# A three-stage graph network on one core: nineteen dense tiles instead of eighteen, products over 224 columns, and the packing of edges carried into the last stage

## The chip, the core and the metric

One core of a Trainium2 chip runs the whole kernel. Its engines are TensorE (PE, matrix products; PEld is its weight load), VectorE (DVE), ScalarE (ACT), GpSimd (POOL, which here only issues gathers) and SyncE (SP, which issues the other transfers). Each engine runs its own list of instructions in order, and they meet through semaphores. The metric is the device time in microseconds from the first to the last instruction; lower is better.

## The reference

The reference takes 6,250 nodes with 128 features and 106,250 edges sorted by destination (every node has an edge to itself). It computes, cut to what matters:

```python
h = relu(layernorm(x))
for W, b in ((W1, b1), (W2, b2)):                 # two graph convolutions
    h = h @ W
    h = segment_sum(h[src] * dinv[src] * dinv[dst], dst) + b
x = x + h
h = relu(layernorm(x))
C  = 0.5 * (cos(edge_weight * pi / 5) + 1) * (edge_weight < 5)
Wf = (silu(edge_attr @ mlp_w1 + mlp_b1) @ mlp_w2 + mlp_b2) * C   # one row an edge
agg = segment_sum((h @ lin1_w)[src] * Wf, dst) / count(dst)
x = x + silu(agg @ lin2_w + lin2_b) @ lin_w + lin_b
```

Edges with a weight of 5 or more give nothing in the second half. With these inputs that leaves about a quarter of the edges, called active here.

## The kernel before, in words

Edges stand in 208 groups of 512 (four chunks of 128). Nodes stand in 49 blocks of 128, and all sums over destinations gather in one accumulator in SBUF, acc, features by nodes.

**Passes 1 and 2** are the two graph convolutions. A group is handled in one of two ways. A gathered group has its source rows fetched by GpSimd with four indirect transfers (L1086, one a chunk) into a ring of four slots; TensorE sums them by destination over a window of 64 columns (L2093, twelve bf16 matmuls, since a row is kept as three bf16 parts; L2089 for the first fourteen groups), and VectorE adds the window to acc (L1632). GpSimd may start group n when the sum of group n - 4 is done (L1099). A dense tile replaces the gathers of seven groups that follow one another: a count matrix, nodes by destination columns, is built chunk by chunk on TensorE (L2111, from one-hot matrices that VectorE writes at L1638 and L1641; ScalarE copies it to the tile called adjacency at L1238), and then multiplied with the whole node table, which lies in SBUF as table_parts: 49 blocks by three parts, 147 matmuls of 232 columns (L2156). VectorE adds the product to acc (L1673). Eighteen tiles start at groups 0, 11, 22 and so on. Fourteen are built in pass 1, used there, stored to DRAM in sevenths (kept_tiles) and loaded again in pass 2; four "late" ones are gathered in pass 1, and built and used in pass 2. So pass 1 gathers 110 groups, pass 2 gathers 82.

**Packing** gets the active edges together. For each of the 208 groups, SP loads the edge rows (L817, five buffers edge_in), VectorE writes a selection matrix (pack_select, L1615) and copies three fields beside the edge rows (edge_fields, L1621), TensorE multiplies (pack, L2129 and L2130, into the bank ps_pack), and ScalarE copies two pieces to their places (pack_out, L1288). 26 packs make a run of 27 tiles of 128 packed edges; after a run, TensorE turns its fields (turn_packed, L2138 and L2139), VectorE reads them (read_packed), and SP stores the run (store_packed, L829). There are eight runs, and packed_read counts those that are read.

**The last stage** takes 54 groups of four packed tiles. For group h: hidden(h) multiplies the edge rows (L2284, from pieces of nine groups that SP loads back at L869), ScalarE applies silu (L1305), edge_filter gives the 128 filter values an edge (L2196, L2200), VectorE multiplies them with the gathered rows (packed_message, L1853), TensorE sums by destination (sum_packed, L2292) and VectorE adds to acc (L1867). Blocks of 128 nodes that are complete go through node_3 on TensorE (L2188, L2192) and VectorE (L1759, L1763, L1765). Six products that nobody reads (unused_products, L2303) stand ahead of each sum, and 24 ahead of the first filter.

**What sets the order** is a planner in Python at the head of the kernel. first_pass and second_pass deal the chunks to be counted, the products, the additions and the updates of node blocks out to "slots", one for each gathered group; place_packs deals out the packs. Before, 136 packs lie in slots 9 to 105 of pass 1, five (BETWEEN) between the passes, and 67 in slots 0 to 68 of pass 2. In pass 2 the last product lies seven slots (REST_SLOTS) ahead of the end, and two slots behind that SP waits for all products, then loads the first two pieces over the count matrices' memory. Each engine then walks through the same slots and issues what the plan says.

## Time and profile before

| what | number |
|---|---|
| median of three runs (lowest, highest) | 1391.36 us (1388.66, 1393.45) |
| profiled execution, span from first to last instruction | 1389.8 us |
| PE busy | 1219.1 us, 88% of the span |
| DVE busy | 921.9 us, 66% |
| ACT busy | 575.7 us, 41% |
| POOL busy | 1037.3 us, 75% |
| chain that ended last | PE 48%, POOL 27%, issue 10%, ACT 5%, DMA 5% |

The page gives no time of the profiled execution other than its span. The stages follow one another: preparation to 64.7 us, the gathers of pass 1 to 652, those of pass 2 from 664 to 1084, those of the last stage from 1100 to 1371. A busy share is a mean over stages with different limits, so each stage has to be read by itself: which engine has no gap there, and what do the others wait for. "issue" ahead of a gather on POOL is time in which the profile shows nothing that it waited for. In a timeline, matmuls overlap with the next ones at their ends, so prices are read from start to start.

### The profile page before, as it was taken

Reading aid. Unit: us, or ns where it says so; the run is one execution under the profiler, and the core shown is the slowest. Engines: PE = TensorE matmul, PEld = TensorE weight load, DVE = VectorE, ACT = ScalarE, POOL = GpSimd, SP = SyncE. Lnnn points to the kernel's source line nnn. Section 1 sums busy time; section 2 is a strip of 40 time slices with the busy share of each in tenths; the row PEclk is TensorE's granted clock in tenths of the full one; section 3 lists DMA queues with packets and bytes.
Section 4 is the critical chain, followed back from the end, with each engine's and each line's share of the span. In section 5 each row is a group of like instructions: output and inputs, shape, how many; then the busy total and the mean of one; then the engine's idle time right before and its main releaser. Section 6 shows DMA issues by size and latency. Waiting matters only on the chain.

```text
span 1389.8 us, 36571 instructions
## 1 busy us (share of the span) xinstructions
PE 1219.1 (88%) x12470; PEld 1062.8 (76%) x12470; DVE 921.9 (66%) x3242; ACT 575.7 (41%) x1296; POOL 1037.3 (75%) x1041
## 2 busy tenths in 40 slices
PE   5357999999989999995699999999995798999896
PEld 2246888788888888884599999999995466676674
DVE  8886677787867977884255566576555455566564
ACT  6757665675665666752133224223210111222121
POOL 9877777777777777775677777777777477777773
PEclk9955999999999999996699999999997698999997
DMA  5345677677767767777678978978968424544432
GB/s 141 96 128 160 197 213 201 195 216 216 210 192 226 213 199 222 208 234 216 208 206 249 268 216 253 268 199 253 269 176 198 103 65 120 121 102 119 115 99 59
DMA packets 260404, 255.29 MB, mean 184 GB/s; under 512 B 136277, under 2 KB 217866, under 8 KB 259319
## 3 DMA queue, kind: packets, MB, share of 16 engines
q1 hardware_dynamic: 217335, 165.00, 41.2%
q0 software_dynamic: 42880, 87.88, 23.5%
q8 instruction: 105, 1.72, 0.5%
q14 instruction: 84, 0.69, 0.2%
HBM read 182.45 MB, written 70.31 MB: 182 GB/s over the span
## 4 chain that ended last, share of the span: by engine, by line
PE 48%; POOL 27%; issue 10%; ACT 5%; DMA 5%; ACTq 3%; DVE 2%; POOLq 0%; SPq 0%; DVEq 0%
PE ps_product L2156 25%; POOL ring_parts L1086 22%; PE ps_banks L2111 6%; ACT adjacency L1238 4%; PE ps_pack L2129 3%; PE ps_banks L2093 3%; PE ps_pack L2130 2%; ACTq L1275 2%; DMA ring_parts<-node_table,packed_src 2%; DMA ring_parts<-node_table,src_idx 1%; PE ps_banks L2200 1%; PE ps_banks L2292 1%; POOL test_flags L1043 1%; ACT packed_T L1288 1%; DMA edge_in<-in_edge_attr_dram 1%
## 5 line engine op out<-in xcount | busy, mean ns | idle before, releaser
L2156 PE MATMUL ps_product<-adjacency,table_parts 128*128 128x232 bf16 x4704 | 535.6, 265 | 0.6 <-DVE acc L1673 0.6
L1086 POOL DMA_INDIRECT ring_parts<-node_table_parts,src_idx x384 | 393.6, 1025 | 117.0 <-issue 114.3
L1086 POOL DMA_INDIRECT ring_parts<-node_table,src_idx x384 | 380.3, 990 | 132.0 <-issue 117.3
L2156 PEld LDWEIGHTS ps_product<-adjacency,table_parts 128*128 128x128 bf16 x4704 | 456.1, 99 | 8.4 <-DVE acc L1673 1.0
L1238 ACT CAST adjacency<-ps_banks 128x550 f32 x504 | 337.3, 669 | 283.9 <-PE ps_banks L2111 217.7
L1086 POOL DMA_INDIRECT ring_parts<-node_table,packed_src x216 | 206.0, 954 | 81.2 <-issue 64.6
L2111 PE MATMUL ps_banks<-code_onehot,lo_onehot 128*128 128x400 bf16 (+2 forms) x1494 | 219.5, 268 | 17.9 <-ACT adjacency L1238 13.1
L1641 DVE TENSOR_SCALAR code_onehot<-code_iota,code_T 128x600 bf16<-128x600 bf16 x504 | 179.9, 385 | 26.0 <-PE ps_banks L2111 24.8
L2111 PEld LDWEIGHTS ps_banks<-code_onehot,lo_onehot 128*128 128x128 bf16 x1494 | 143.0, 117 | 66.3 <-issue 25.8
L1288 ACT COPY packed_T<-ps_pack 67x96 f32 x416 | 97.9, 235 | 193.8 <-PE ps_pack L2130 152.2
L2129 PE MATMUL ps_pack<-pack_onehot,edge_in 128*67 128x96 f32 x832 | 132.1, 257 | 11.7 <-DMA edge_in<-in_edge_attr_dram 5.9
L2093 PE MATMUL ps_banks<-onehot,ring_parts 128*128 128x64 bf16 x2136 | 94.2, 195 | 49.2 <-issue 18.9
L2093 PEld LDWEIGHTS ps_banks<-onehot,ring_parts 128*128 128x128 bf16 x2136 | 86.4, 99 | 57.2 <-issue 51.0
L1615 DVE TENSOR_TENSOR pack_onehot<-lo_iota,rank 128x384 f32<-128x384 bf16 x208 | 112.1, 552 | 9.3 <-PE ps_pack L2130 8.5
L2130 PE MATMUL ps_pack<-pack_onehot,edge_in 128*67 128x56 f32 x832 | 116.5, 223 | 0.0
L1632 DVE TENSOR_TENSOR acc<-acc,ps_banks 128x64 f32 x192 | 42.4, 221 | 109.9 <-PE ps_banks L2093 62.8
L1853 DVE SCALAR_TENSOR_TENSOR ring_parts<-ps_banks,packed_dst,ring_parts 128x128 f32<-128x128 f32 x216 | 60.8, 344 | 78.9 <-DMA ring_parts<-node_table,packed_src 71.5
L2129 PEld LDWEIGHTS ps_pack<-pack_onehot,edge_in 128*67 128x67 f32 x832 | 90.0, 145 | 12.6 <-issue 6.4
L2130 PEld LDWEIGHTS ps_pack<-pack_onehot,edge_in 128*67 128x67 f32 x832 | 95.6, 144 | 0.0
L1608 DVE TENSOR_TENSOR onehot<-iota_b,rel 128x256 bf16<-128x256 bf16 (+1 forms) x192 | 79.1, 412 | 0.0
L1867 DVE TENSOR_TENSOR acc<-acc,ps_banks 128x64 f32 x216 | 47.6, 220 | 38.0 <-PE ps_banks L2292 15.4
L2292 PE MATMUL ps_banks<-onehot,ring_parts 128*128 128x64 f32 x432 | 58.3, 281 | 14.3 <-DVE ring_parts L1853 14.3
(285 smaller groups left out, 1488.7 us busy)
## 6 DMA issues: line engine op xcount, KB each, us to landing
kept_tiles<-adjacency SPq DMA_DIRECT2D x98, 406.0 KB
adjacency<-kept_tiles SPq DMA_DIRECT2D x98, 406.0 KB
edge_in<-in_edge_attr_dram SPq DMA_DIRECT2D x207, 128.0 KB
packed_attr<-packed_T SPq DMA_DIRECT2D x8, 864.0 KB
adjacency<-packed_attr SPq DMA_DIRECT2D x6, 1152.0 KB, 9.1
ring_parts<-node_table,src_idx POOLq DMA_INDIRECT x384
ring_parts<-node_table_parts,src_idx POOLq DMA_INDIRECT x384
node_table_parts<-table_parts SPq DMA_DIRECT2D x7, 672.0 KB, 3.8
```

Source lines behind the costliest of these rows:

```text
L1086: gps.indirect_dma_start(to, None, rows, bass.IndirectOffsetOnAxis(index, 0)).then_inc(gathered[s], 16)
L1238: nc.scalar.copy(adjacency[:, b, :, bass.ds(at, n)], count_columns(m, 0, n).rearrange("p n b -> p b n")).then_inc(chunk_copied, 1)
L1288: nc.scalar.copy(packed_T[:, run % 2, bass.ds(at[pair], PACK_WINDOW)], packed_columns(batch.index(q), pair)).then_inc(packed_out, 1)
L1608: return vec.tensor_tensor(to, iota[:], of.unsqueeze(2).to_broadcast([P, CHUNKS, WINDOW]), ALU.is_equal)
L1615: vec.tensor_tensor(pack_onehot[:, q % 2, :, :], lo_iota[:, 0:PACK_WINDOW, :].rearrange("p w k -> p k w"), rank[:, q, :].unsqueeze(2).to_b ...
L1641: vec.tensor_scalar(code_onehot[:, m % CODE_SETS, :], code_iota[:], code_T[:].bitcast(F32)[:, at:at + 1], None, ALU.is_equal).then_inc(chu ...
L2093: last = mm(to, ring_parts[:, s, k, part * F:(part + 1) * F], onehot_b[:, half, k, :], start=(k == 0 and part == 0), stop=(k == CHUNKS - 1 ...
L2111: return mm(count_columns(m, at, last - first), left(n), code.rearrange("p (n b) -> p n b", b=HIGH), start=start, stop=stop)
L2129: mm(to, edge_in[:, s, k + 1, :], pack_onehot[:, q % 2, k + 1, :], start=True, stop=False)
L2130: last = mm(to[:, 0:PACK_FIRST], edge_in[:, s, k, :], pack_onehot[:, q % 2, k, 0:PACK_FIRST], start=False, stop=True)
L2156: product = mm(ps_product[:, 0:COLS], table_parts[:, k, part, :], adjacency[:, buffer_of(c, tile), k, :], start=(k == 0 and part == 0), st ...
L2292: last = mm(ps_agg[:, h % 2, k * WINDOW:(k + 1) * WINDOW], ring[:, h % SLOTS, k, :], onehot[:, h % 2, k, :], start=True, stop=True)
```

## The change

Tiles start at group 10 and every ten groups (10, 20, ..., 190), nineteen of them; the same four count as late, so fifteen are kept. Pass 1 gathers 103 groups and pass 2 gathers 75. Products and their addition run over 224 columns, and a new test in the preparation checks that a tile's destinations fit in them. 15 tiles are multiplied in pass 1 (2,205 matmuls instead of 2,058) and 19 in pass 2 (2,793 instead of 2,646). 99 packs now lie in slots of pass 1, five between the passes, 64 in slots 1 to 66 of pass 2, five behind the slots of pass 2, and 35 in groups 1 to 36 of the last stage, one a group, in a part of the bank ps_count. The runs 6 and 7 are turned in groups 10 and 37 of the last stage. Readers of packed fields wait for the runs that they need (runs_of) instead of all, the last stage's start waits for the five packs, a piece is loaded when its runs are stored, the parameters of the last stage are loaded later, and the second product of a node block uses ps_node, behind a new wait on v_added. The unused products read another tile.

```diff
 COLS = 232
+USED = 224
 TILE_GROUPS = 7
 TILE_CHUNKS = TILE_GROUPS * CHUNKS
-TILE_STEP, TILES = 11, 18
+TILE_FIRST, TILE_STEP, TILES = 10, 10, 19
...
-PACK_REST = 12
+PACK_REST = 8
...
+LAST_STAGE_PACKS = 37
...
-        return TILE_STEP * tile
+        return TILE_FIRST + TILE_STEP * tile
...
-        update_slots(plan, last_group, add_slots, 1.5, slots - 2)
+        update_slots(plan, last_group, add_slots, 1.2, slots - 2)
...
-    PLAN = [None, first_pass(), second_pass()]
+    PLAN = [None, first_pass(), second_pass(), Pass(list(range(PG)), [])]
...
         slots += [(2, n) for n in range(SLOT_COUNT[2] - PACK_REST)]
+        slots += [(2, SLOT_COUNT[2])] * BETWEEN
+        slots += [(3, h) for h in range(1, LAST_STAGE_PACKS + 1)]
...
+        def pack_bank(q):
+            return ps_count[:, 2, :] if q >= FIRST_LATE_PACK else ps_pack[:]
+
...
-            return ps_count[:, 0 if j in PACKED_TAIL[1:] else 2, 0:F]
+            return ps_count[:, 0, 0:F] if j in PACKED_TAIL[1:] else ps_node[:, P:P + F]
+
+        def runs_of(h):
+            return (CHUNKS * h + CHUNKS - 1) // CAP + 1
...
+            def wait_runs_stored(run):
+                for b in range(2):
+                    wait(sp, attr_stored[b], 16 * len(range(b, run + 1, 2)))
+
...
                     wait(sp, hidden_done, PIECE * (i - 1))
+                    wait_runs_stored(min(PT - 1, (i + 1) * PIECE * CHUNKS - 1) // CAP)
...
-                        if c == 2 and n == LAST_PACK_SLOT + 4:
-                            for b in range(2):
-                                sp.wait_ge(attr_stored[b], 16 * SUPERS // 2)
-                            sp.wait_ge(packed_read, SUPERS)
-                            late_params()
                         if c == 2 and n == SLOT_COUNT[2] - REST_SLOTS + 2:
                             sp.wait_ge(part_used[2], PARTS * TILES)
+                            late_params()
                             for i in range(2):
...
                 for h in range(PG):
+                    for q in PLAN[3].attrs.get(h, []):
+                        load_attr(q)
+                    if h in PLAN[3].ends:
+                        store_packed(PLAN[3].ends[h])
                     if h % PIECE == 2 and h > PIECE:
                         load_piece(h // PIECE + 1)
...
-                pool.wait_ge(packed_read, SUPERS)
                 for h in range(PG):
                     wait(pool, summed[3], h - SLOTS + 1)
+                    pool.wait_ge(packed_read, runs_of(h))
...
+                    for q in PLAN[3].packs.get(h, []):
+                        places = packed_places([q])
+                        pack_out(q, [q], places[q], 0)
+                        zero_behind(q)
...
-                to = acc[:, bass.ds(at, COLS)]
-                acc_done(vec.tensor_tensor(to, to, ps_product[:, 0:COLS], ALU.add), tile_added[c], order + 1)
+                to = acc[:, bass.ds(at, USED)]
+                acc_done(vec.tensor_tensor(to, to, ps_product[:, 0:USED], ALU.add), tile_added[c], order + 1)
...
-                            pack_select(q)
-                            edge_fields(q)
+                    for q in plan.packs.get(SLOT_COUNT[c], []) + PLAN[c + 1].packs.get(0, []):
+                        pack_select(q)
+                        edge_fields(q)
...
-                dve.wait_ge(late_loaded, LATE)
+                split_bias()
                 for h in range(PG):
+                    if h in PLAN[3].ends:
+                        read_packed(PLAN[3].ends[h])
+                    for q in PLAN[3].packs.get(h + 1, []):
+                        edge_fields(q)
+                    dve.wait_ge(packed_read, runs_of(h))
                     packed_onehot(h)
...
+                    for q in PLAN[3].packs.get(h + 1, []):
+                        pack_select(q)
...
-                    product = mm(ps_product[:, 0:COLS], table_parts[:, k, part, :],
-                                 adjacency[:, buffer_of(c, tile), k, :],
+                    product = mm(ps_product[:, 0:USED], table_parts[:, k, part, :],
+                                 adjacency[:, buffer_of(c, tile), k, 0:USED],
...
+                    wait(pe, v_added, j - 1 if j in PACKED_TAIL[1:] else j)
...
+                        for batch in batches(plan.packs.get(last, [])):
+                            for q in batch:
+                                pack(q, batch)
...
-                pe.wait_ge(packed_read, SUPERS)
+                pe.wait_ge(packed_read, EARLY_RUNS)
+                wait(pe, packed_out, PACK_PAIRS * FIRST_LATE_PACK)
                 def unused_products(bank, count):
 
                     for _ in range(count):
-                        mm(ps_agg[:, bank, 0:2 * F], table_parts[:, 0, 0, :], table_parts[:, 0, 1:3, :].rearrange("p t f -> p (t f)"),
-                           start=True, stop=True)
+                        mm(ps_agg[:, bank, 0:2 * F], code_onehot[:, 0, 0:F], code_onehot[:, 1, 0:2 * F], start=True, stop=True)
...
+                    if h in PLAN[3].ends:
+                        turn_packed(PLAN[3].ends[h])
+                    for q in PLAN[3].packs.get(h, []):
+                        pack(q, [q])
```

On TensorE at the start of the last stage, before (the rows of L2181 are a node block of pass 2, L2303 the unused products):

```order
L2181 MATMUL ps_node<-lin_sb,row_space 128x128
L2178 MATMUL ps_banks<-ident,z_row 128x128 x2
L2181 MATMUL ps_banks<-lin_sb,row_space 128x128 x2
L2284 MATMUL ps_product<-adjacency,mlp_w_sb 128x512
L2284 MATMUL ps_pack<-adjacency,mlp_w_sb 128x512
L2303 MATMUL ps_banks<-table_parts 128x256 x24
L2196 MATMUL ps_banks<-b_parts,b_ones 128x512
L2200 MATMUL ps_banks<-mlp_w_sb,hidden_T 128x128 x4
```

and after (L2169 and L2170 are a pack, L2329 hidden, L2349 the unused products, L2238 and L2242 the filter):

```order
L2222 MATMUL ps_banks<-lin_sb,row_space 128x128 x2
...
L2169 MATMUL ps_pack<-pack_onehot,edge_in 67x96
L2170 MATMUL ps_pack<-pack_onehot,edge_in 67x56
L2169 MATMUL ps_pack<-pack_onehot,edge_in 67x96
L2170 MATMUL ps_pack<-pack_onehot,edge_in 67x56
L2329 MATMUL ps_product<-adjacency,mlp_w_sb 128x512
L2329 MATMUL ps_pack<-adjacency,mlp_w_sb 128x512
L2349 MATMUL ps_banks<-code_onehot 128x256 x24
L2238 MATMUL ps_banks<-b_parts,b_ones 128x512
L2242 MATMUL ps_banks<-mlp_w_sb,hidden_T 128x128 x4
```

Five packs, of which the last one's four rows are shown, stand between the last node blocks and the first hidden layer, which before followed at once.

On TensorE in a group of the last stage with a node block, before (from hidden to the next hidden):

```order
L2284 MATMUL ps_pack<-adjacency,mlp_w_sb 128x512
L2196 MATMUL ps_banks<-b_parts,b_ones 128x512
L2200 MATMUL ps_banks<-mlp_w_sb,hidden_T 128x128 x4
L2188 MATMUL ps_node<-z_T,lin_sb 128x128
L2303 MATMUL ps_banks<-table_parts 128x256 x6
L2292 MATMUL ps_banks<-onehot,ring_parts 128x64 x4
L2192 MATMUL ps_banks<-lin_sb,z_row 128x128
L2284 MATMUL ps_product<-adjacency,mlp_w_sb 128x512
```

and after, in one of the groups 2 to 36 (L2230 and L2234 are node_3, L2337 the packed sum):

```order
L2329 MATMUL ps_pack<-adjacency,mlp_w_sb 128x512
L2238 MATMUL ps_banks<-b_parts,b_ones 128x512
L2242 MATMUL ps_banks<-mlp_w_sb,hidden_T 128x128 x4
L2230 MATMUL ps_node<-z_T,lin_sb 128x128
L2349 MATMUL ps_banks<-code_onehot 128x256 x6
L2337 MATMUL ps_banks<-onehot,ring_parts 128x64 x4
L2234 MATMUL ps_node<-lin_sb,z_row 128x128
L2169 MATMUL ps_banks<-pack_onehot,edge_in 67x96
L2170 MATMUL ps_banks<-pack_onehot,edge_in 67x56
L2169 MATMUL ps_banks<-pack_onehot,edge_in 67x96
L2170 MATMUL ps_banks<-pack_onehot,edge_in 67x56
L2329 MATMUL ps_product<-adjacency,mlp_w_sb 128x512
```

The four matmuls of a pack come behind the sum and the node block's second product, ahead of the next group's hidden layer.

On SP at the end of pass 2, before (L784 and L786 load the parameters of the last stage, L793 and L810 store node blocks, L801 loads one, L869 loads the pieces):

```order
L786 DMA mlp_b_col<-in_L_gnn_mlp_b_dram 128x1
L786 DMA lin_b_col<-in_L_gnn_lin_b_dram 128x1
L810 DMA x_mid<-row_space 128x128 x2
L793 DMA node_table<-row_out 128x128
L801 DMA row_space<-in_x_dram 128x128
L810 DMA x_mid<-row_space 128x128
L793 DMA node_table<-row_out 128x128
L801 DMA row_space<-in_x_dram 128x128
L793 DMA node_table<-row_out 128x128
L801 DMA row_space<-in_x_dram 128x128
L869 DMA adjacency<-packed_attr 64x4608 x2
L810 DMA x_mid<-row_space 128x128
```

and after (L808 and L810 the parameters, L817 and L834 the stores, L825 the load, L898 the pieces):

```order
L825 DMA row_space<-in_x_dram 128x128
L817 DMA node_table<-row_out 128x128
L825 DMA row_space<-in_x_dram 128x128
L808 DMA mlp_w_sb<-in_L_gnn_mlp_w_dram 64x128
L808 DMA mlp_w_sb<-in_L_gnn_mlp_w_dram 128x128
L808 DMA lin_sb<-in_L_gnn_lin_w_dram 128x128 x2
L808 DMA lin_b_all<-in_L_gnn_lin_b_dram 128x128
L808 DMA mlp_b_all<-in_L_gnn_mlp_b_dram 3x128
L810 DMA mlp_b_col<-in_L_gnn_mlp_b_dram 128x1
L810 DMA lin_b_col<-in_L_gnn_lin_b_dram 128x1
L898 DMA adjacency<-packed_attr 64x4608 x2
L834 DMA x_mid<-row_space 128x128
```

The parameters were loaded a few node blocks ahead of the pieces and now stand right ahead of them, behind the wait for all products.

## Rows read from the trace of the kernel before

**Rows 1.** Groups of instructions by line, POOL, 64.7 to 652.1 us: line, operation, names, count | busy us, mean ns | idle before.

```profile
L1086 POOL DMA_INDIRECT ring_parts<-node_table_parts,src_idx x384 | 393.6, 1025 | 117.0 <-issue 114.3 <-PE ps_banks L2093 2.7
```

**Rows 2.** The same, POOL, pass 2, 664.2 to 1084.4 us.

```profile
L1086 POOL DMA_INDIRECT ring_parts<-node_table,src_idx x328 | 320.3, 977 | 111.9 <-issue 97.5 <-DMA node_table<-row_space 12.2 <-PE ps_banks L2093 2.1
```

**Rows 3.** The same, POOL, last stage, 1099.8 to 1371.5 us.

```profile
L1086 POOL DMA_INDIRECT ring_parts<-node_table,packed_src x216 | 206.0, 954 | 81.2 <-issue 64.6 <-DMA node_table<-row_out 15.6 <-PE ps_banks L2292 0.9
```

**Rows 4.** Waits of POOL, 64.7 to 1371.5 us: us in total, times, longest.

```profile
POOL ring_parts L1086 <- issue: 296.2, 962, 3.3
...
POOL ring_parts L1086 <- PE ps_banks L2093: 4.9, 16, 0.3
```

**Rows 5.** Stretches: us, busy time of PE, PEld, DVE, ACT, POOL, clock, DMA share, GB/s.

```profile
380.00:620.00 240.00, 223.69 (x2705) 203.27 (x2703) 189.86 (x646) 155.17 (x323) 185.44 (x180) 0.99 0.72 213
...
800.00:950.00 150.00, 150.00 (x1823) 145.89 (x1821) 96.11 (x364) 45.86 (x119) 114.38 (x117) 1.00 0.83 237
...
1058.00:1100.00 42.00, 19.82 (x133) 12.47 (x131) 21.74 (x90) 4.61 (x10) 19.98 (x23) 0.55 0.60 141
...
1200.00:1300.00 100.00, 96.10 (x599) 69.25 (x597) 59.31 (x231) 21.43 (x40) 75.59 (x81) 0.97 0.53 124
```

**Rows 6.** Timeline of PE in pass 2: start, us, line, operation, names, count [idle before].

```profile
741.87 0.51 PE L2093 MATMUL ps_banks<-onehot,ring_parts 128*128 128x64 bf16 x12
742.22 0.74 PE L2111 MATMUL ps_banks<-code_onehot,lo_onehot 128*128 128x400 bf16 x6
742.80 0.33 PE L2129 MATMUL ps_pack<-pack_onehot,edge_in 128*67 128x96 f32 x2
...
743.25 0.27 PE L2130 MATMUL ps_pack<-pack_onehot,edge_in 128*67 128x56 f32 x2
743.36 3.73 PE L2156 MATMUL ps_product<-adjacency,table_parts 128*128 128x232 bf16 x36
746.93 0.40 PE L2181 MATMUL ps_node<-lin_sb,row_space 128*128 128x128 f32 x2
```

**Rows 7.** Groups by line, PE, 684 to 1058 us: the turns of three runs.

```profile
L2138 PE MATMUL ps_pack<-ident,packed_T 3*128 3x3 f32 x81 | 5.5, 198 | 0.0
```

**Rows 8.** Timeline of PE between the passes.

```profile
663.47 0.56 PE L2129 MATMUL ps_pack<-pack_onehot,edge_in 128*67 128x96 f32 x2 [1.65 <-DVE edge_in L1621]
...
667.62 0.56 PE L2129 MATMUL ps_pack<-pack_onehot,edge_in 128*67 128x96 f32 x2 [1.74 <-ACT packed_T L1288]
...
673.88 0.80 PE L2093 MATMUL ps_banks<-onehot,ring_parts 128*128 128x64 bf16 x12 [0.80 <-DMA ring_parts<-node_table,src_idx]
680.61 0.59 PE L2129 MATMUL ps_pack<-pack_onehot,edge_in 128*67 128x96 f32 x2 [5.94 <-DMA edge_in<-in_edge_attr_dram]
```

**Rows 9.** Timeline of PE, the last products of pass 2.

```profile
1056.77 1.75 PE L2156 MATMUL ps_product<-adjacency,table_parts 128*128 128x232 bf16 x16
```

**Rows 10.** Timeline of POOL, the last gather of pass 2.

```profile
1083.33 0.94 POOL L1086 DMA_INDIRECT ring_parts<-node_table,src_idx  x1 [0.30 <-issue]
```

**Rows 11.** Timeline of PE, the tail of pass 2.

```profile
1074.37 0.80 PE L2093 MATMUL ps_banks<-onehot,ring_parts 128*128 128x64 bf16 x12 [10.49 <-DMA ring_parts<-node_table,src_idx]
...
1087.55 0.80 PE L2093 MATMUL ps_banks<-onehot,ring_parts 128*128 128x64 bf16 x12 [0.35 <-DVE acc L1632]
```

**Rows 12.** Timeline of SP's queue, the tail of pass 2.

```profile
1063.28 1.10 SPq L869 DMA_DIRECT2D adjacency<-packed_attr  x2
```

**Rows 13.** Timeline of DVE, the first message of the last stage.

```profile
1106.36 1.13 DVE L1853 SCALAR_TENSOR_TENSOR ring_parts<-ps_banks,packed_dst,ring_parts 128x128 f32<-128x128 f32 x4 [10.50 <-DMA ring_parts<-node_table,packed_src]
```

**Rows 14.** Timeline of DVE between the passes, the first of five selects.

```profile
662.71 0.55 DVE L1615 TENSOR_TENSOR pack_onehot<-lo_iota,rank 128x384 f32<-128x384 bf16 x1
```

**Rows 15.** Timeline of PE in the last stage: two packed sums, and the last.

```profile
1232.14 1.00 PE L2292 MATMUL ps_banks<-onehot,ring_parts 128*128 128x64 f32 x8
...
1236.59 1.00 PE L2292 MATMUL ps_banks<-onehot,ring_parts 128*128 128x64 f32 x8
...
1375.82 1.97 PE L2292 MATMUL ps_banks<-onehot,ring_parts 128*128 128x64 f32 x8 [4.17 <-DVE ring_parts L1853]
```

123 lines of the change are left out of this document (67 added, 56 removed).

## The prediction

> **What bounds the kernel now.** I read the span first, then each stage by the engine that is never idle in it, then the waits at the seams. The profiled execution spans 1389.8 us, the first line of the page, which gives no other time of that execution; the median of the three runs shown is 1391.36, 1.6 above. The sum is made on the span and 1.6 is added at the end.
>
> GpSimd issues 440 gathers in pass 1, 328 in pass 2 and 216 in the last stage. Of 384 gathers from the split table, each takes 1.025 us and has 0.305 idle ahead of it (117.0/384), 1.33 in all; in pass 2 it is (320.3 + 97.5)/328 = 1.27; in the last stage 0.954 + 0.30 = 1.25, 5.02 for the four of a group [rows 1 to 3]. The idle part is named "issue": of all waits in the gather stretches TensorE's window sums have caused 4.9 us against 296.2 us of issue [rows 4]. So GpSimd runs back to back through all three stages and the ring of four slots hardly ever stops it. That is the first thing to see.
>
> The second is that TensorE is close behind. From 380 to 620 us it is busy 223.7 of 240 us (93%; the 240 us before look the same), in 800 to 950 it is busy all 150; from 1058 to 1100 only 19.8 of 42, in 1200 to 1300 96.1 of 100 [rows 5]. So a gather that goes saves time only as far as TensorE can follow.
>
> **Unit prices on TensorE**, from starts that follow one another [rows 6]: 36 products from 743.36 to 746.93, 0.099 each; a window sum of 12 matmuls 0.35 (741.87 to 742.22), 0.029 a matmul; two counted chunks 0.58 (to 742.80), so 0.29 a chunk; a pack 0.56 (to 743.36). A matmul of 232 columns costs 70 ns more than one of 64, 0.42 ns a column, so 224 columns save 3.3 ns a product; no row has 224, and the bounds are 0 and 3.4, 8 columns of 232 of the whole 99 ns.
>
> **Pass 1.** 110 slots become 103: 28 gathers go. At 1.25 to 1.33 that is 35 to 37 us for GpSimd. TensorE gets 147 more products (+14.6), 3.3 ns off 2,205 of them (-7.3), 28 more counted chunks (+8.1), 7 fewer window sums (-2.5), 37 fewer packs (-20.7) and two fewer turns of 28 small matmuls, about 2 each (-4; three took 5.5 busy [rows 7], and the fetch of their rows comes on top): -12. So TensorE's work falls by 12 while GpSimd's falls by 36. From 140 to 620 us its 452 busy us of 480 become some 441 of 447. It holds, narrowly: "busy" counts the overlap of a matmul's end with the next. VectorE gives up 37 selects and gets 28 code rows, and follows. Bounds: 37 (GpSimd alone) and 12 (TensorE alone); I take 32, near the GpSimd end, since the wait rows say that it sets the pace today, less some 4 for slots in which TensorE's 24 to 30 products now last longer than four gathers.
>
> **Between the passes** five packs stay as they are. In slot 0 the window sum at 673.88 is followed by 5.94 idle, until the edge rows of the next pack land [rows 8]; such a pack now comes in slot 1, and the turn of run 3 (about 2) stands in slot 0.
>
> **Pass 2.** 82 slots become 75. TensorE: +147 products (+14.6), 2,793 narrower (-9.2), 7 window sums (-2.5), 3 packs (-1.7): +1.2, and the start 5.9 - 2 earlier, so the products end 3 us earlier, at 1055.5 instead of 1058.5 (1056.77 + 1.75 [rows 9]). Here the 28 gathers don't count one for one, as TensorE is already busy without a gap [rows 5]. They count at the tail: now GpSimd is hardly ahead and issues another 25.8 us after the products, to 1084.3 [rows 10]. From 680.6 to 1058.5 TensorE took 75 slots of 5.04 us, against GpSimd's 5.1; the same work, 1.2 more, in 68 slots is 5.6 a slot, so GpSimd stands at the ring's end, four groups ahead, and has some three of the seven groups behind the last product left, about 16 us. Its last gather would end at 1071.6, 13 earlier. But in the tail a window sum waits 10.49 for a gather's rows while the two piece loads, issued at 1063.28, are on the way [rows 11, 12]; these loads, now behind eight parameter loads on SP's queue, meet the last gathers. I put the last sum at 1079 (1071.6 and some 8 of that wait) instead of 1087.55: -8 (bounds -14, no collision, and -4, a collision twice as long).
>
> **Last stage.** Before, VectorE waits 10.50 us for the first rows, and hidden(0), the 24 fill products and filter(0) lie in that hole [rows 13]. Now five packs stand ahead of hidden(0). Between the passes such a chain runs from the first select at 662.71 to the window sum at 673.88, 11.2 us, with TensorE waiting 1.74 for ScalarE's copies [rows 8, 14]. The hole hides none of it from TensorE: filter(0), and so the first message, come 11 later. GpSimd isn't stopped: four groups of the ring are 20 us, and sum(0) still falls at their end. From there TensorE must do 36 groups with a pack at no more than GpSimd's 5.02. A group with a node step takes 4.45 (1232.14 to 1236.59 [rows 15]); with a pack at 0.56 it is 5.0, at the busy time of a pack standing alone (two rows like that of 0.33 and two like that of 0.27 [rows 6]) 5.6. Two turns add 4. Reckoned from a sum(0) at 1119, 36 x 5.0 + 4 + 17 x 4.4 ends at 1378, against a last sum now at 1375.8 [rows 15]: +2. At 5.6 it is +24. New waits (the v bank before node_3's first part, edge rows, the store of the last run ahead of the last piece load) are satisfied a group or more ahead; a miss costs one group's slack. I take +5. A gather whose rows land late is hidden, as TensorE is itself some 11 us behind. Bounds 0 and +24.
>
> A rule speaks against this. The gathers take 1025 ns in pass 1, where VectorE is busy 190 of 240 us, and 954 in the last stage, where it is busy 59 of 100 [rows 1, 3, 5]. The Trainium skill (SBUF — State Buffer, "SBUF: two separate sides") says that GpSimd and a VectorE operation in a two-port mode take one port pair from each other, so that descriptors for a gather wait. By that rule 36 selects and field copies in the last stage would lengthen up to 144 gathers by up to 71 ns, an estimate of 10 us, and the sum would end near 1366 if GpSimd set the pace there; the rows show the lengthening, not its reason, and in my sum TensorE sets the pace.
>
> Sum: -32 - 8 + 5 = -35; 1389.8 - 35 = 1354.8, and 1356 against the median.
>
> **Rivals.**
> 1. TensorE sets pass 1. For: 94% busy there, more chunks per slot. Against: 4.9 us of GpSimd's waits. Then -12 - 8 + 5 = -15: 1376. A half form: a product of 224 columns costs what one of 232 does. Then pass 2's products end 9 later and pass 1's TensorE has 7 more, say -25 there: 1372.
> 2. GpSimd sets everything and all 56 gathers go: -56 x 1.28 = -72, 1319. Against: the full 150 of 150 in pass 2.
> 3. Slower. In the last stage each pack becomes a link between engines rather than four matmuls: select, matmuls, two copies, and only then the next, as between the passes, where a pair takes 4.15 (663.47 to 667.62), 2.07 a pack. Then 36 x (2.07 - 0.56) = 54 more, 1356 + 54 = 1410. It decides from about 1 us more per pack. For: the same engines and handoffs in those rows. Against: in the last stage one pack a group, with copies due a group later.
> 4. The tests for the fast path fail on the new bound of 224 columns. The reference's destinations fill at most 219 in these tiles; under 1 in 100.
>
> **Chances.** Forecast 0.68, own range 1343 to 1364; rival 1 with its half form 0.18 (1365 to 1378); rival 2 0.06; rival 3, with the little of rival 4, 0.06; no change within 0.3% (4.2 us, about what a measurement here can tell) 0.02. Faster 0.92, same 0.02, slower 0.06. The range reaches to rival 1 and a little below the forecast's own: 1340 to 1375.
>
> **What would show it.** Pass 1: first to last gather some 553 us where 440 gathers at 1.33 now take 585, waits on window sums still a few us; if these grow to tens, TensorE has it. Pass 2: products end near 35 us earlier than 1058.5, then at most 16 us of gathers. Last stage: sums 4.9 to 5.1 apart for 36 groups, then 4.4; first message 11 after its old distance from the last row store; GpSimd's gathers held there by the packed sums, where they hardly wait now. The forecast is wrong if the pass-1 stretch shrinks by under 25, or the last stage grows by over 15.

## The result, and the profile after

The changed kernel takes 1382.85 us (median of 5, 1380.9 to 1387.55) against 1391.36 (median of 5, 1388.66 to 1394.64): a ratio of 0.9941, 95% interval 0.992 to 0.9963. That is 8.5 us faster, where 35 were forecast, and outside the range of 1340 to 1375. The profiled execution spans 1379.2 us (1380.9 us in all), 10.6 less than the span of before.

The two traces, cut where a stage's first gather starts (the rows follow below):

| stretch | before, us | after, us | change | forecast |
|---|---|---|---|---|
| start to first gather of pass 2 | 664.3 | 651.9 | -12.4 | -32 |
| from there to first gather of the last stage | 435.6 | 427.1 | -8.5 | -8 |
| from there to the end | 289.9 | 300.2 | +10.3 | +5 |

Pass 1 holds most of the miss (19.6 of some 24 us). Each trace is one execution, and executions of one text differ: two of the changed kernel with 232 columns, shown below, differ by 5.5 us in pass 1. The first gathers of pass 2 and of the last stage after the change, from the timeline of POOL (start, us, engine, line, operation, count, idle before):

```profile
651.88 0.95 POOL L1116 DMA_INDIRECT ring_parts<-node_table,src_idx  x1 [16.98 <-DMA node_table<-row_space]
...
1078.97 1.12 POOL L1116 DMA_INDIRECT ring_parts<-node_table,packed_src  x1 [16.83 <-DMA node_table<-row_out]
```

The groups by line of POOL, after the change, in pass 1 and in the last stage (busy us, mean ns | idle before, and what ended it):

```profile
L1116 POOL DMA_INDIRECT ring_parts<-node_table_parts,src_idx x356 | 363.4, 1021 | 129.8 <-issue 105.4 <-PE ps_banks L2133 24.4
...
L1116 POOL DMA_INDIRECT ring_parts<-node_table,packed_src x216 | 206.2, 955 | 89.5 <-issue 63.7 <-DMA node_table<-row_out 16.8 <-PE ps_banks L2337 9.0
```

In pass 1 the 28 gathers are gone (356 where [rows 1] have 384) and one costs what it did, but GpSimd now waits 24.4 us for window sums. By the prediction's own sign ("if these grow to tens, TensorE has it") that is TensorE. TensorE's own row says otherwise. Stretches after the change (us; busy time and count of PE, PEld, DVE, ACT, POOL; clock, DMA share, GB/s):

```profile
380.00:600.00 220.00, 204.27 (x2421) 180.65 (x2420) 168.04 (x571) 140.07 (x276) 157.26 (x155) 0.98 0.66 195
800.00:950.00 150.00, 150.00 (x1827) 146.87 (x1825) 96.81 (x372) 48.46 (x120) 103.86 (x106) 1.00 0.86 247
1200.00:1280.00 80.00, 80.00 (x593) 62.18 (x593) 57.96 (x220) 24.08 (x63) 60.76 (x64) 1.00 0.57 134
```

TensorE is busy 93% from 380 to 600 us, as before in [rows 5]: it has more products to do and is not fuller. So it waits as well. The waits of PE from 140 to 600 us (engine, line, waited for: us in total, times, longest), first of before, then of after:

```profile
PE ps_banks L2111 <- ACT adjacency L1238: 8.7, 26, 0.8
```

```profile
PE ps_banks L2151 <- ACT adjacency L1268: 27.8, 36, 4.4
```

L1268 (L1238 before) is ScalarE's copy of a counted chunk from its PSUM bank into the adjacency tile; L2151 is the count of a later chunk, which needs that bank. ScalarE was busy 140 of 220 us, so its engine isn't full. What has no slack here is its queue of instructions, and that stands only in the chain of waits. Of the changed kernel from 405 to 424 us (shares by line, then pieces: start, us, what; "ACTq" is ScalarE's sequencer):

```profile
by line: ACT adjacency L1268 50.3%; issue 21.4%; ACTq L1305 9.8%; ACT packed_T L1318 8.6%; ACTq L1254 6.9%; ACTq L1268 4.3%; ACTq L1318 2.0%; ACTq L619 1.4%
...
408.25 0.51 ACTq L1254
408.79 0.48 ACTq L1305
...
409.46 0.63 ACT adjacency L1268
...
413.69 0.30 ACTq L1254
414.01 0.89 ACTq L1305
...
415.08 0.63 ACT adjacency L1268
```

The shares of ACT and ACTq add up to 83% here; over all of 140 to 600 us the chain is mixed (L1268 30.5%, products 13.9%, L1254 9.0%, L1305 7.5%). L1254, in `chunk_columns`, loads the column numbers of a slot's chunks from SBUF into registers; L1305 does so for a pack's places. Both stand on ScalarE's queue ahead of the copies that use them. The records of that load from 140 to 600 us (count: ns min/median/max, first and last start), before and after:

```profile
L1224 ACTq TENSOR_LOAD <-chunk_at x86: 304/319/2095, 146.1 to 596.4; - x86
```

```profile
L1254 ACTq TENSOR_LOAD <-chunk_at x81: 317/1119/4407, 137.6 to 595.8; - x81
```

The same instruction has gone from a median of 319 to 1119 ns. Added up, these loads took 53.4 us before and 95.7 after in 460 us. Set beside the plan, most records sort by their size and place. Four numbers from a multiple of four on took 0.31 us; two took 0.50, three 0.71, four from elsewhere 0.92, five from elsewhere 1.12. That is 0.3 and some 0.2 for each further value, where the aligned four counts as one value. Five from a multiple of four on fit that only at their shortest (0.54 us); in the changed kernel most of them took longer, with a median of 1.11. Before, most slots of pass 1 carried four chunks from a multiple of four on: 28 chunks of a tile in seven slots. After, 28 chunks stand in six slots or five, so there are fives, sixes and odd starts.

### The profile page after: what moved, and what is told of

It is laid out like the page before. It is cut to its first block, busy times and chain, and to the rows that moved or that the text cites. A ratio compares the mean times of both kernels' runs of the same rounds, so it can differ in the third digit from the quotient of the medians.

```text
span 1379.2 us, 37086 instructions
## 1 busy us (share of the span) xinstructions
PE 1225.7 (89%) x12679; PEld 1072.5 (78%) x12679; DVE 923.7 (67%) x3252; ACT 593.4 (43%) x1324; POOL 980.8 (71%) x988
## 4 chain that ended last, share of the span: by engine, by line
PE 37%; POOL 23%; issue 14%; ACT 14%; ACTq 8%; DMA 2%; DVE 2%; SPq 1%; POOLq 0%; DVEq 0%
PE ps_product L2197 22%; POOL ring_parts L1116 19%; ACT adjacency L1268 12%; PE ps_banks L2151 5%; ACTq L1254 3%; ACTq L1305 3%; PE ps_pack L2169 2%; PE ps_banks L2133 2%; ACT packed_T L1318 2%; PE ps_pack L2170 1%; DMA ring_parts<-node_table,src_idx 1%; ACTq L1268 1%; POOL test_flags L1072 1%; POOL violations L1073 1%; PE ps_pack L2179 1%
## 5 line engine op out<-in xcount | busy, mean ns | idle before, releaser
L2197 PE MATMUL ps_product<-adjacency,table_parts 128*128 128x224 bf16 x4998 | 552.2, 261 | 0.3 <-DVE acc L1708 0.3
L1268 ACT CAST adjacency<-ps_banks 128x550 f32 (+1 forms) x532 | 354.5, 666 | 307.1 <-PE ps_banks L2151 213.0
L2197 PEld LDWEIGHTS ps_product<-adjacency,table_parts 128*128 128x128 bf16 x4998 | 476.5, 99 | 2.4 <-DVE acc L1708 0.6
L1116 POOL DMA_INDIRECT ring_parts<-node_table,src_idx x356 | 353.7, 994 | 153.6 <-issue 109.4
L1116 POOL DMA_INDIRECT ring_parts<-node_table_parts,src_idx x356 | 363.4, 1021 | 129.8 <-issue 105.4
L2151 PE MATMUL ps_banks<-code_onehot,lo_onehot 128*128 128x400 bf16 (+2 forms) x1577 | 230.3, 266 | 37.2 <-ACT adjacency L1268 34.2
L2151 PEld LDWEIGHTS ps_banks<-code_onehot,lo_onehot 128*128 128x128 bf16 x1577 | 146.3, 116 | 99.2 <-issue 44.7
L1318 ACT COPY packed_T<-ps_pack 67x96 f32 x346 | 81.4, 235 | 186.5 <-PE ps_pack L2170 163.7
L2169 PE MATMUL ps_pack<-pack_onehot,edge_in 128*67 128x96 f32 x692 | 112.4, 259 | 10.7 <-ACT packed_T L1318 7.5
L2133 PE MATMUL ps_banks<-onehot,ring_parts 128*128 128x64 bf16 x1968 | 86.1, 195 | 19.7 <-DMA ring_parts<-node_table,src_idx 12.4
L2170 PE MATMUL ps_pack<-pack_onehot,edge_in 128*67 128x56 f32 x692 | 97.5, 224 | 0.0
L2169 PEld LDWEIGHTS ps_pack<-pack_onehot,edge_in 128*67 128x67 f32 x692 | 75.8, 147 | 12.2 <-issue 12.2
L2170 PEld LDWEIGHTS ps_pack<-pack_onehot,edge_in 128*67 128x67 f32 x692 | 80.4, 145 | 0.0
L1673 DVE TENSOR_TENSOR lo_onehot<-lo_iota,lo_T 128x512 bf16<-128x512 bf16 x133 | 55.7, 419 | 31.2 <-PE ps_banks L2151 30.5
```

The source lines that it names most:

```text
L1116: gps.indirect_dma_start(to, None, rows, bass.IndirectOffsetOnAxis(index, 0)).then_inc(gathered[s], 16)
L1268: nc.scalar.copy(adjacency[:, b, :, bass.ds(at, n)], count_columns(m, 0, n).rearrange("p n b -> p b n")).then_inc(chunk_copied, 1)
L1318: nc.scalar.copy(packed_T[:, run % 2, bass.ds(at[pair], PACK_WINDOW)], packed_columns(q, place, pair)).then_inc(packed_out, 1)
L2133: last = mm(to, ring_parts[:, s, k, part * F:(part + 1) * F], onehot_b[:, half, k, :], start=(k == 0 and part == 0), stop=(k == CHUNKS - 1 ...
L2151: return mm(count_columns(m, at, last - first), left(n), code.rearrange("p (n b) -> p n b", b=HIGH), start=start, stop=stop)
L2169: mm(to, edge_in[:, s, k + 1, :], pack_onehot[:, q % 2, k + 1, :], start=True, stop=False)
```

## The experiments

Theory A: ScalarE's register loads hold the copies, these TensorE's counts, these the sums and so GpSimd. Theory B (the prediction's rival 1): TensorE itself sets pass 1 by what it must do.

**The loads mended.** The changed kernel, with each aligned four loaded once and kept:

```
-                at = tile * TILE_CHUNKS + first
...
+                for m, tile, q in chunks:
+                    at = tile * TILE_CHUNKS + q // CHUNKS * CHUNKS
+                    if at not in quads:
+                        _, quads[at] = nc.values_load_multi_w_load_instructions(
+                            chunk_at[0:1, at:at + CHUNKS], engines=[ACTIVATION], ...
+                    columns.append(quads[at][q % CHUNKS])
```

> The changed kernel, but ScalarE reads the column numbers of the counted chunks in aligned fours, each four once, instead of one read a slot of the four to six numbers that the slot needs. Theory A (ScalarE paces pass 1 of the changed kernel: its register reads take 0.32 us for an aligned four but 1.12 for five and 0.92 for a four that isn't aligned, and the shorter slot plan gives mostly fives): reads in pass 1 fall from about 95 to 40 us, the first gather of pass 2 comes 8 to 16 us earlier than 651.9, total 1367 to 1375. Theory B (TensorE paces pass 1, with its 147 products more): within 2 us of the changed kernel's 1383. Theory C (the kept tiles' stores or other transfers hold the row fetches): also within 2 us.

1361.77 us, ratio to before 0.978 [0.9759, 0.98]: 21 us off the changed kernel by this alone, more than the 8 to 16 expected. There are more loads than in the changed kernel (103 for 81), but together they take 51.6 us instead of 95.7. The loads of the packs' places, L1305, stay as they were. Its loads from 140 to 600 us, TensorE's waits for copies and its busy row there, GpSimd's group in pass 1, the chain from 140 to 600 us and the first gather of pass 2:

```profile
L1258 ACTq TENSOR_LOAD <-chunk_at x103: 305/312/1386, 140.0 to 599.5; - x103
...
PE ps_banks L2156 <- ACT adjacency L1273: 14.2, 13, 1.5
...
140.00:600.00 460.00, 441.53 (x5362) 405.17 (x5359) 371.61 (x1255) 310.18 (x607) 355.44 (x344) 0.99 0.69 208
...
L1116 POOL DMA_INDIRECT ring_parts<-node_table_parts,src_idx x356 | 368.4, 1035 | 108.5 <-issue 108.5
...
by line: POOL ring_parts L1116 77.6%; issue 22.7%
...
630.44 0.95 POOL L1116 DMA_INDIRECT ring_parts<-node_table,src_idx  x1 [13.30 <-DMA node_table<-row_space]
```

The loads are short again, GpSimd's waits for sums are gone from its group, and pass 1 ends 33.8 us earlier than before (664.28 to 630.44). TensorE is busy 441.5 of 460 us with the same products: it could do that work at this pace, so B falls. The chain runs through GpSimd alone now, which is what the prediction had assumed. Theory C of the expectation, transfers that hold the rows, falls with it, as no transfer was changed.

**The loads made long in the old plan.** Two forms: one number more behind each load, and one more ahead of it, so that it is unaligned too:

```
+ chunk_at[0:1, at - more:at - more + len(chunks) + 1]      (before_long_reads)
+ chunk_at[0:1, at - less:at + len(chunks)]                 (before_odd_reads)
```

> The kernel before, but each read of the chunks' column numbers takes one number more than it needs (five where it had an aligned four). Theory A: the reads of pass 1 go from about 60 to 115 us; before, ScalarE had 112 us of waits for TensorE in pass 1 to take that up, but not all in the right slots, so pass 1 becomes 5 to 25 us longer and the total 1396 to 1416. Theories B and C: no change, 1391 within 3.

> The kernel before, with each read of the chunks' column numbers beginning one number earlier, so that nearly all are of five numbers that don't begin at a multiple of four (1.12 us instead of 0.31). In before_long_reads the reads between 140 and 600 us grew only from 53 to 81 us, and nothing changed; here they should grow to 105 to 120. Theory A: ScalarE takes over the pace of pass 1 somewhere on that way, total 1396 to 1412. Rival: with the old plan of four chunks in most slots ScalarE's waits still take it up, 1390 to 1395, and then it is the reads together with the larger number of chunks a slot that pace the changed kernel.

The first: 1392.61 us, ratio 0.9995 [0.9982, 1.0008], no change, where 5 to 25 us were expected. The second: 1421.67 us against 1393.02 of before in the same session, ratio 1.0187 [1.0156, 1.0218]: 26 to 29 us more, and more than expected. Their loads from 140 to 600 us, in this order, then of the second TensorE's waits in that stretch, GpSimd's from 64 to 680 us and the first gather of pass 2:

```profile
L1225 ACTq TENSOR_LOAD <-chunk_at x85: 534/658/2649, 144.4 to 594.4; - x85
```

```profile
L1225 ACTq TENSOR_LOAD <-chunk_at x80: 753/1132/6153, 144.6 to 598.0; - x80
...
PE ps_banks L2112 <- ACT adjacency L1239: 41.1, 72, 2.7
...
POOL ring_parts L1086 <- PE ps_banks L2094: 36.3, 31, 3.1
...
693.30 0.94 POOL L1086 DMA_INDIRECT ring_parts<-node_table,src_idx  x1 [15.60 <-DMA node_table<-row_space]
```

Five numbers from a multiple of four on, 65 of these 85 loads, took 0.54 us in the median (0.66 is the median of all 85), not the 1.12 that the expectation had for any five. The sum of the loads rose from 53.4 to 81.0 us, and pass 1 became no longer. Five from an odd place take 1.13; the sum rose to 117.6, and the whole chain shows: TensorE waits 41.1 us for copies (8.7 before), GpSimd 36.3 for sums, pass 1 ends 29 us later. So the old plan, with not one gather, product or chunk changed, can be slowed by its loads. 81 us of loads in this stretch cost nothing with the old plan's four chunks a slot, 117.6 cost 29. I take from the pair that the load's place counts; that it costs time once a slot's copies and loads together leave ScalarE no slack is how I read it, not shown slot by slot.

**The products' width.** The changed kernel with `USED = 232` (used_232 and quads_232 are the same text), and the same on top of the short loads (quads_and_232):

> The changed kernel with products and additions over 232 columns as before (nineteen tiles and late packs stay). 3.3 ns more for each of 2,205 and 2,793 products. Theory A: pass 1 is paced by ScalarE and keeps its length within 3 us, pass 2 is paced by TensorE and gets 9 longer: +7 to +12 on 1383. Theory B: both get longer, +14 to +19.

> The changed kernel with 232 columns once more, one look: pass 2's products 9 to 11 us longer from the first gather of pass 2 to the last product (391.2 with 224 columns), as in used_232; the length of pass 1 shows how far it varies from run to run (587 and 581 us so far).

> Aligned reads and 232 columns. If GpSimd paces pass 1 once ScalarE's reads are short, the 7 us that TensorE gets there cost 0 to 3 us, and pass 2 gets 9 to 10 longer: 1370 to 1374. If TensorE is at its limit in pass 1 as well, 1376 to 1380.

1391.65 us (ratio 1.0001 [0.9979, 1.0023]) and, in one run as quads_232, 1391.44: 8.8 more than with 224 columns, all that the change had gained. From the first gather of pass 2 to the last product it is 401 us in either, and 391 in the changed kernel; the others here with the same pass 2 and 224 columns (no_fill_in_pack_groups, quad_loads) took 394, so the price is 7 to 10 us. Pass 1, from its first gather to the first of pass 2, is 581 and 587 us with 232 columns, and 587 in the changed kernel: TensorE's additional 7 us don't show there, which speaks against B once more. With the loads mended: 1372.11 (one run) against 1361.77, 403.4 in pass 2 against 394, 9.4 more where 9 to 10 were expected; pass 1 ends at 630.92, hardly later than without (630.44), though 30% of the chain from 140 to 600 us are TensorE's products there: it is close behind GpSimd. The products of pass 2 at either width, with 232 in the changed kernel and with 224 beside the short loads (ns min/median/max):

```profile
L2197 PE MATMUL ps_product<-adjacency,table_parts x2793: 262/263/401, 659.8 to 1047.1; 128*128 128x232 bf16 x200
```

```profile
L2202 PE MATMUL ps_product<-adjacency,table_parts x2793: 259/259/394, 644.1 to 1024.2; 128*128 128x224 bf16 x200
```

3 to 4 ns each, 2,793 times: the price by columns holds, and it shows where TensorE is without a gap and not in pass 1.

**The last stage.** What do the 35 packs cost there? First the changed kernel without the 6 fill products in groups that hold a pack:

```
- unused_products((h - 1) % 2, KEEP_WARM)
+ unused_products((h - 1) % 2, 0 if PLAN[3].packs.get(h, []) else KEEP_WARM)
```

> The changed kernel without the six unused products in the groups of the last stage that carry a pack. If TensorE paces those groups (5.01 us apart, of which 0.65 is the fill), the sums there come 4.4 apart until the gathers' 5.02 paces, and the last stage ends 4 to 9 us earlier: 1374 to 1379. If the fill holds up the clock, gaps appear in which the granted clock falls and the stage ends no earlier or later: 1383 to 1395.

1383.43 us, ratio 0.9932 [0.9912, 0.9952]: as the changed kernel. Sums came 3.9 to 4.4 us apart up to 1135 us, at a clock of 1.00; then came late sums and the first turn, and the granted clock was low for part of each of the next two stretches. Two stretches of this kernel (columns as above; the third from the end is the clock, of full speed):

```profile
1140.00:1200.00 60.00, 58.77 (x366) 44.91 (x365) 40.29 (x158) 15.95 (x41) 44.27 (x46) 0.83 0.64 145
1200.00:1280.00 80.00, 74.17 (x412) 55.61 (x410) 48.91 (x188) 19.92 (x53) 56.08 (x60) 0.79 0.50 120
```

What leaving out the fill gains, the clock takes back: sums there stood up to 8.17 us apart. With the fill the clock is 1.00 from 1200 to 1280 us. Since sums came closer without the fill for as long as the clock held, TensorE sets the 5.01 us of a group with a pack.

Then the five packs that stand ahead of hidden(0) moved away, on top of the short loads. Once into late slots of pass 2 (`PACK_REST = 1`), once into the last stage (groups 5, 12, 19, 26 and 33 carry two), and the latter with the read-back of packed rows behind the flush:

```
- slots += [(2, SLOT_COUNT[2])] * BETWEEN
- slots += [(3, h) for h in range(1, LAST_STAGE_PACKS + 1)]
+ slots += [(3, h) for h in range(1, LAST_STAGE_PACKS + 1) for _ in range(2 if h % 7 == 5 else 1)]
...
  packed_flush(h - 1)
+ if h in PLAN[3].ends:
+     read_packed(PLAN[3].ends[h])
```

> The changed kernel with aligned reads (as quad_loads), and the five packs that stand behind pass 2, ahead of the first hidden layer, moved into slots 69 to 73 of pass 2, where TensorE waits for gathers. If those five packs cost their serial chain (some 11 us of the 19.1 us from the last stage's first gather to its first message), the first message comes 8 to 12 us earlier, and the last stage is then paced by the gathers' 5.02 us: total 1351 to 1356 against 1361.8. Rival: in the tail of pass 2 the same chain lengthens the last window sums and node steps by as much as it saves: 1359 to 1364.

> The changed kernel with aligned reads, and the five packs ahead of the first hidden layer spread over the last stage: groups 5, 12, 19, 26 and 33 carry two packs, nothing stands ahead of the first hidden layer, and the tail of pass 2 stays as it was. If the chain of five packs ahead of the first message is what the last stage lost, first gather to first message falls from 19.1 to about 7 us, GpSimd's gathers run unheld (271 us), and the total is 1351 to 1356 against 1361.8. Rival: TensorE paces the whole stage by its sum of work, which is the same, so that only the gaps in the chain (some 5 us) come back: 1356 to 1360.

> The same, and VectorE reads the fields of the runs 6 and 7 behind the flush of its group instead of ahead of the group's message. In the changed kernel VectorE waits there for TensorE's turn at the group's end, and the sums stand 9.55 and 7.78 us apart instead of 5.01. If that is a loss that TensorE carries on, 3 to 7 us less than quads_spread_packs; if the gathers pace the stage by then, no change.

None is faster than the kernel with short loads alone (1361.77), where 1351 to 1356 were expected of the first two: 1371.77 (ratio to before 0.9848 [0.9819, 0.9878]) and 1371.64 (0.9837 [0.9814, 0.986]) are slower, and 1369.06 (0.9804 [0.9766, 0.9842]) is by its median, with intervals that overlap. The read-back moved behind the flush gained 2.6 by the medians, which is within the noise. In pass 2 the packs made the stretch from first gather to last product 4.5 us longer (398.5 for 394.0), and the last stage's gathers start 9 later than in the kernel with short loads, 2 of them from pass 1. Spread, they brought the first message to 9.5 us after the first gather (19.1 in the kernel with short loads), the hole filled as meant, and then the stage starved. The timeline of VectorE and TensorE in the spread kernel (quads_spread_packs; start, us, line, operation, idle before), and its stretch:

```profile
1129.88 1.12 DVE L1891 SCALAR_TENSOR_TENSOR ring_parts<-ps_banks,packed_dst,ring_parts 128x128 f32<-128x128 f32 x4 [6.04 <-DMA ring_parts<-node_table,packed_src]
...
1134.78 1.81 PE L2342 MATMUL ps_banks<-onehot,ring_parts 128*128 128x64 f32 x8
1145.32 1.81 PE L2342 MATMUL ps_banks<-onehot,ring_parts 128*128 128x64 f32 x8
...
1120.00:1160.00 40.00, 34.45 (x189) 26.40 (x187) 17.72 (x73) 7.11 (x19) 23.35 (x26) 0.70 0.55 128
```

VectorE waits for gathered rows, and a piece load of nine groups, issued on SP's queue at 1120.88, moves at the same time; TensorE has gaps, its clock falls to 0.70 of full speed, a sum takes 1.81 instead of 1.00, and sums stand 10 us apart. The turn of a run, for which VectorE waits 10.7 us here, isn't the reason: with the read-back behind the flush the same sums still stand 11.5, 10.2 and 9.4 apart. In the spread kernel the sum at 1123.65 starts 5.8 us behind the end of its group's last gather; in the changed kernel it is 12 to 16 us around there, and VectorE waits for no rows from 1079 to 1160. So I read it that the backlog hides late rows, and that the 13 us which the five packs cost ahead of hidden(0) bought that cover.

**Smaller pieces.** If the piece load is what delays the rows, three groups to a load instead of nine should help, most where there is no backlog (the loads also come more often, and nine groups instead of eighteen are loaded in the tail of pass 2):

```
- PIECE = 9
+ PIECE, PART = 9, 3
...
+ if h % PART == 2:
+     load_piece(h // PART + PIECE // PART)
```

> The changed kernel with aligned reads; the edge rows of the last stage come in transfers of three groups (384 KB) instead of nine (1152 KB), and three of these instead of two of nine are issued in the tail of pass 2. If the piece loads hold up the last gathers' rows (two window sums of pass 2's tail wait 6.96 and 5.65 us in quad_loads), these waits fall to some 3 us in all, and the total is 1352 to 1358 against 1361.8. If the rows are late for another reason, 1360 to 1363.

> quads_spread_read with these smaller transfers. In quads_spread_packs the early first message was lost again in groups 10 to 14, where rows land late behind a piece load and the sums then stand 10 to 11 us apart at about half the clock. If the large transfer is the reason, the sums stay at 5.0 us there and the total is 1345 to 1353; if the gap comes from the turn of run 6, 1362 to 1370 as before.

1359.26 us (0.9768 [0.9742, 0.9793]) and, with the packs spread, 1356.9 (1352.77 to 1357.75; 0.9737 [0.9709, 0.9765]). For the first, 2.5 less than with short loads alone, the intervals overlap; for the second, 12 less by the medians than quads_spread_read, the same kernel with large pieces (9 by the ratios), they don't. The first stands between its two expectations, the second 4 above its upper one. Its sums, from the timeline of PE, in the groups that starved:

```profile
1119.39 1.00 PE L2344 MATMUL ps_banks<-onehot,ring_parts 128*128 128x64 f32 x8
...
1124.40 1.00 PE L2344 MATMUL ps_banks<-onehot,ring_parts 128*128 128x64 f32 x8
...
1129.41 0.78 PE L2344 MATMUL ps_banks<-onehot,ring_parts 128*128 128x64 f32 x6
```

5.0 apart, where the spread kernel with large pieces had 10 to 11. So the large loads made the rows late; whether by their size or by the moment of their issue was not separated. This last kernel has the lowest median of all that ran, 26 us under the changed one; its lead of 2.4 over quads_small_pieces is within the noise.

## Why the prediction was wrong, step by step

**Pass 1: the step that failed, -32 forecast and -12.4 measured.** What failed is the assumption that the other engines follow, so that GpSimd keeps setting the pace. Its GpSimd side (35 to 37 us) was right, as the kernel with short loads shows: 34.9 us off the end of its last gather. Its check of the others was incomplete. TensorE and VectorE were asked whether they follow; ScalarE was not, though the plan gave it the same 28 additional chunks to copy in fewer slots and another pattern of loads. Those are issued by `chunk_columns`, which the change doesn't touch, and whose records are no busy time of ScalarE. In the changed kernel that gather ends only 17.2 us earlier, and the way from there to the first gather of pass 2 is another 4.8 longer (13.3 with the loads mended, 17.0 in the changed kernel, 12.2 before). That the size came out as in rival 1 (12 us) is chance, as its cause was another: with loads short, TensorE did the same products in time. Of the 24.4 us that GpSimd waits for sums in the changed kernel, the mended loads take away all but 0.3.

**Pass 2: -8 forecast, -8.5 measured**, in part by chance. Last products of the changed kernel, the last gather, a late sum and the piece loads:

```profile
1039.77 3.33 PE L2197 MATMUL ps_product<-adjacency,table_parts 128*128 128x224 bf16 x33
...
1061.20 0.95 POOL L1116 DMA_INDIRECT ring_parts<-node_table,src_idx  x1 [0.30 <-issue]
...
1067.66 0.80 PE L2133 MATMUL ps_banks<-onehot,ring_parts 128*128 128x64 bf16 x12 [4.34 <-DMA ring_parts<-node_table,src_idx]
...
1051.25 1.11 SPq L898 DMA_DIRECT2D adjacency<-packed_attr  x2
```

The products end at 1043.1, 15.4 earlier than before: 12.4 came with pass 1's end, and 3.0 are left, as many as forecast. But in no_fill_in_pack_groups and quad_loads, which have the same pass 2, 0.4 and 0.2 are left, so no run shows that term apart from the noise. GpSimd then issues 19.0 us more, where 16 were forecast and [rows 9, 10] give 25.8; that is 6.7, it is the same in those two kernels, and the way from the last gather to the next stage's first is 1.2 longer than before: 8.5 in all, and 6.4 and 5.5 in the two others. A sum still waits for rows while the piece loads run, 4.34 us where [rows 11] have 10.49. The saving of 3.3 ns a product, of which no row of before had a price, held (7 to 10 us for 2,793, and 3 to 4 ns in the records).

**Last stage: +5 forecast, +10.3 measured**, within its bounds of 0 to 24. Its working came to +2, to which 3 were added without a term of their own, and two of its terms were too small. The first is the chain ahead of hidden(0). The first message stands 19.5 us behind the first gather (1098.48 and 1078.97), where it was 6.5 (1106.36 in [rows 13], and 1099.88): 13 more, 11 forecast. The first packed sum starts at 1101.32, 22.4 behind the first gather, where 19 were forecast: 3 of the 8 us between the working and the result. Timeline of VectorE and TensorE after, with two of the links of that chain, and two sums of the steady part:

```profile
1098.48 1.12 DVE L1886 SCALAR_TENSOR_TENSOR ring_parts<-ps_banks,packed_dst,ring_parts 128x128 f32<-128x128 f32 x4 [12.45 <-PE ps_banks L2242]
...
1081.48 0.56 PE L2169 MATMUL ps_pack<-pack_onehot,edge_in 128*67 128x96 f32 x2 [1.71 <-ACT packed_T L1318]
...
1088.40 2.04 PE L2329 MATMUL ps_product<-adjacency,mlp_w_sb 64*128 64x512 f32 x2 [0.94 <-ACT packed_T L1318]
...
1209.01 1.00 PE L2337 MATMUL ps_banks<-onehot,ring_parts 128*128 128x64 f32 x8
...
1214.02 1.00 PE L2337 MATMUL ps_banks<-onehot,ring_parts 128*128 128x64 f32 x8
```

The steady part came as forecast: sums 5.01 us apart with a pack and 4.45 without, so a pack adds 0.56, the lower of its two prices. Of the 36 groups counted, the one with the first turn has no pack. Rival 3, a pack as a link of 2.07 us, is refuted.

The second term is the two turns, put at 2 each. One of them, and the first hidden matmuls after it and a group later:

```profile
1144.70 1.00 PE L2337 MATMUL ps_banks<-onehot,ring_parts 128*128 128x64 f32 x8
...
1145.91 1.82 PE L2179 MATMUL ps_banks<-ident,packed_T 3*128 3x3 f32 x27
1147.60 0.60 PE L2180 MATMUL ps_banks<-packed_T,ones 1*128 1x27 f32 x2
1148.13 2.07 PE L2329 MATMUL ps_product<-adjacency,mlp_w_sb 64*128 64x512 f32 x2
...
1154.25 1.10 PE L2337 MATMUL ps_banks<-onehot,ring_parts 128*128 128x64 f32 x8
...
1156.11 1.12 PE L2329 MATMUL ps_pack<-adjacency,mlp_w_sb 64*128 64x512 f32 x2
```

And the stretch behind it (columns as above):

```profile
1148.00:1154.00 6.00, 6.00 (x19) 3.66 (x20) 5.23 (x25) 1.05 (x2) 3.80 (x5) 0.50 0.97 217
```

The turn itself takes 2.2 us (1145.91 to 1148.13), as forecast. But behind its 29 tiny matmuls the granted clock is 0.50, the lower of TensorE's two levels (1.2 of 2.4 GHz). The same two hidden matmuls take 2.07 instead of 1.12, and the group with the turn is 9.55 long, 4.5 above its neighbours with a pack. The other turn, at 1284.44, makes its group 7.79 long, 3.3 above 4.45. That is 8 us for two turns where 4 were forecast, the other 4 of those 8. VectorE waits 5.22 us for this turn's result ahead of its message, but TensorE has no gap there, so that wait isn't what lengthens the group. In pass 2 the turns lie between products, and the granted clock of the changed kernel is 1.00 throughout from 670 to 1048 us: no such tail.

**The rule that was weighed.** 1200 to 1280 us have VectorE busy 58 of 80 us, where [rows 5] have 59 of 100, and the gathers of the stage take 955 ns, against 954 in [rows 3]. By the Trainium skill (SBUF — State Buffer, "SBUF: two separate sides") GpSimd's descriptors wait while a VectorE operation in a two-port mode holds the pair of ports. The trace doesn't bear out a price for it in this stage: the estimate was 10 us, and the rows give 1 ns a gather.

**The range** took pass 1's bounds from TensorE and GpSimd alone. With a third engine in the question nothing excluded a smaller gain than rival 1's, and the low gain of pass 1 and the last stage's +10 together put the time 8 above its upper end, 1375, which stood just under the 1376 of rival 1 itself.

## What to carry to other kernels

When a plan is made denser, ask each engine what a slot now holds, and count what its sequencer does too: register loads, which stand in no busy time but on the same queue. Read the chain of waits beside the busy shares; an engine busy 64% was the one that set the pace. And before a hole or a backlog is removed, look at what lands late behind it: here the five packs seem to have covered a transfer, and only with smaller transfers did moving them cost no time.

## What the runs showed of the hardware that I had not expected

- A register load on ScalarE's queue took 0.31 us for four numbers from a multiple of four on, and 0.54 for most fives from there in before_long_reads; 1.13 for five from an odd place. Some records are far longer (2095 ns before, 4407 after, 6153 with the odd loads), and in the changed kernel most fives from a multiple of four on took over 0.54; no run tells why, and that stays open.
- A turn of 29 tiny matmuls takes 2.2 us and was followed by 6 us at the lower clock (0.50 from 1148 to 1154 us), and the two groups with a turn are 5.1 and 3.3 us longer than one with neither turn nor pack, some 2.9 and 1.3 of them beyond the turn itself. No run left a turn out, so that the turn causes the fall is argued, not shown. A turn is not the only thing ahead of a low clock in the last stage: where TensorE waited for late rows it was low too (0.70 in the spread kernel from 1120 to 1160 us), and so it was in the kernel before, which has no turn there (0.67 from 1158 to 1178 us, with TensorE busy 17.7 of 20).
- Beside one load of nine groups gathered rows came 6 us late where no backlog hid it; with loads of three groups the sums there kept their 5.0 us.
